# A mixture-of-experts stage: inner layer with its units on partitions, first weights loaded with each block's rows

## The chip, the cores and the metric

One Trainium2 chip, one of its cores. The metric is the device time of one execution in microseconds (us). A core has TensorE (matrix products into PSUM), VectorE (DVE), ScalarE (ACT), GpSimd (POOL) and SyncE (SP), which here only issues DMA transfers. Each runs its own list of instructions in order and waits on semaphores for the others.

## The reference

Two layers of a decoder over 8192 tokens (128 sequences of 64) of 128 numbers. Each layer adds to x an attention, a cross attention and a mixture of experts. The two mixtures, cut to what matters:

```python
# layer 0: 8 experts, 2 picks a token, inner width 256, biases, a capacity per expert
h  = gelu(einsum('ecd,edf->ecf', buf, w1) + b1[:, None, :])
eo = einsum('ecf,efd->ecd', h, w2) + b2[:, None, :]
# layer 1: 16 experts, 4 picks a token, inner width 176, no biases, and a shared expert
g, u = einsum('th,eih->tei', x, gate_proj), einsum('th,eih->tei', x, up_proj)
y = einsum('tei,ehi,te->th', silu(g) * u, down_proj, combine_w)
y = y + silu(x @ shared_gate_w.T) * (x @ shared_up_w.T) @ shared_down_w.T
```

All numbers are 32-bit floats.

## The kernel before

Six stages follow each other: attention, cross attention, mixture (layer 0), attention, cross attention, mixture (layer 1). `routed_experts` builds both mixtures; `gated` is true for the second.

A mixture has three phases. In the first, tokens are routed in 8 batches; POOL writes each token's normalised row, with its number in a 129th column, into a DRAM table sorted by expert (`moe_slots`, line 1440). In the last, the weighted results of each token are read back and added to x. Between them stands the loop over blocks that the change concerns: NB blocks of 128 rows, 136 in the first mixture and 272 in the second, each belonging to one expert. Which expert a block has is known only at run time: VectorE writes tables of offsets (`row_at`, `weights_at`, and `bias_at` in the first mixture), and each engine that needs one loads it into a register (`value_load`).

The loop is written out by hand, engine by engine. For block b:

- SP (`load_sp`, lines 1500 to 1506) waits until a slot of the ring `XS` (8 slots) is free, which VectorE's copy `target_dve` (line 1596) tells, and until the load of block b - 4 has landed. It loads the row offset into a register and issues one DMA of 128 rows.
- TensorE turns the rows (line 1512), so that the 128 features lie on partitions, and ScalarE copies them out of PSUM (`xT`, line 1548).
- TensorE makes the inner layer (`gate_up_pe`, line 1521): the stationary operand is `xT`, the moving one the expert's weights in SBUF at a register's offset, 256 columns in the first mixture, 352 (gate and up) in the second. Tokens are on partitions, inner units along the free axis.
- First mixture: VectorE adds the bias (line 1560), ScalarE makes the gelu (1553). Second: ScalarE makes the silu of the gate (1567), VectorE multiplies with up (1574).
- TensorE turns the inner values, in two pieces of 128 and the rest (`turn_h_pe`, 1531), and VectorE copies them out (`hT_dve`, 1583 and 1586), so that the inner units lie on partitions.
- TensorE makes the outer layer, two products added up in PSUM (`down_pe`, 1540). VectorE (1602, with a bias) or, in the second mixture, ScalarE (1609) copies the result to SBUF, and POOL scatters its rows to DRAM (1617).

The engines run at a distance: in round u TensorE turns the rows of block u, turns the inner values of block u - 3, makes the outer layer of block u - 4 and the inner layer of block u - 1 (`GU, TURN_H, DOWN = 1, 3, 4`), and then loads the weight offset of block u (line 1515).

All weights are put into SBUF at the start. The second mixture's are turned by TensorE and copied into `moe1_experts` by VectorE and ScalarE (`hidden_turns`, lines 1943 on).

Of the kernel before, what the change touches and what calls it, by code (L numbers as in the profile page):

```python
# [1160 lines left out]
def routed_experts(st, tag, w, experts, picks, hidden, gated, scales_count, capacity=None, out_dram=None):  # L1161
# [11 lines left out]
    WIDTH = 2 * hidden if gated else hidden  # L1173
    STRIDE = w.stride
    XS_RING, Y_RING, YL_RING, H_RING, FLIGHT, BODY, ROWS_RING, NTH = 8, 8, 4, 4, 4, 8, 3, 34
    GU, TURN_H, DOWN = 1, 3, 4
    rows_dram = nc.dram_tensor(f"{tag}_slots", [SPARE + E * 128, ROW], FP32).ap()
    y_dram = nc.dram_tensor(f"{tag}_results", [TOKENS * K + E * 128, DIM], FP32).ap()
    with ExitStack() as mem:
# [22 lines left out]
        weights_at, row_at = sb("weights_at", [1, NB], INT32), sb("row_at", [1, NB], INT32)  # L1202
        if not gated:
            bias = sb("bias", [128, E, 3 * 128])
            bias_at = sb("bias_at", [1, NB], INT32)
        XS = sb("XS", [128, XS_RING, ROW])
        xT = sb("xT", [128, 2, 128])
        if gated:
            G = sb("G", [128, 2, hidden])
            SG, SH = sb("SG", [128, 512]), sb("SH", [128, SHARED, 512])  # L1210
        H = sb("H", [128, H_RING, hidden])
# [6 lines left out]
    GU_BANK, HT_BANK, Y_BANK = 2, 4, 6  # L1218
# [9 lines left out]
    gu_ready, h_summed, h_ready = sem("gu_ready"), sem("h_summed"), sem("h_ready")  # L1228
    h_turned, hT_copied, y_ready, y_copied = sem("h_turned"), sem("hT_copied"), sem("y_ready"), sem("y_copied")
# [216 lines left out]
    def tables_dve(dve):  # L1446
# [31 lines left out]
        link(dve.tensor_scalar(weights_at[:, :], expert_f[:, :], float(STRIDE), None, ALU.mult))  # L1478
        if not gated:
            link(dve.tensor_scalar(bias_at[:, :], expert_f[:, :], 384.0, None, ALU.mult))  # L1480
# [4 lines left out]
    PADS_AT, TABLES = 3, 7 + 2 * STEPS + 4 * (NB // NTH) + (3 if gated else 4)  # L1485
# [14 lines left out]
    def load_sp(sp, b):  # L1500
        i, x = divmod(b, BODY)
        c = x % FLIGHT
        after(sp, block_loaded[c], 16 * (2 * i + x // FLIGHT))
        after(sp, target_ready, b - XS_RING + 1)
        at = sp.value_load(row_at[0:1, b:b + 1], min_val=0, max_val=SPARE + (E - 1) * 128)
        sp.dma_start(XS[:, x % XS_RING, :], rows_dram[bass.ds(at, 128), :]).then_inc(block_loaded[c], 16)

    def turn_x_pe(pe, b):
        i, x = divmod(b, BODY)
        pe.wait_ge(block_loaded[x % FLIGHT], 16 * (2 * i + x // FLIGHT + 1))  # L1510
        after(pe, x_copied, b - 1)
        pe.transpose(PS[:, XT_BANK + x % 2, 0:128], XS[:, x % XS_RING, 0:DIM], st.ident[:, :]).then_inc(x_turned, 1)

# [10 lines left out]
    PIECES = [(0, 128), (128, hidden - 128)]  # L1524

    def turn_h_pe(pe, b):
        i, x = divmod(b, BODY)
        after(pe, h_ready, b + 1)
        after(pe, hT_copied, len(PIECES) * (b - 1) if gated else b - 1)
        for p, (first, size) in enumerate(PIECES):  # L1530
            mm = pe.transpose(PS[0:size, HT_BANK + x % 2, 128 * p:128 * p + 128],
                              H[:, x % H_RING, first:first + size], st.ident[:, :])
        mm.then_inc(h_turned, 1)

    def down_pe(pe, b, at):
        x = b % BODY
        after(pe, hT_copied, len(PIECES) * (b + 1) if gated else b + 1)
        after(pe, y_copied, b - 1)
        for p, (_, size) in enumerate(PIECES):
            mm = pe.matmul(PS[:, Y_BANK + x % 2, 0:DIM], HT[0:size, x % 2, 128 * p:128 * p + 128],  # L1540
                           w.experts[0:size, bass.ds(at + (WIDTH + 128 * p), DIM)], start=(p == 0), stop=(p == 1))
        mm.then_inc(y_ready, 1)
# [7 lines left out]
    def gelu_act(act, b):  # L1550
        i, x = divmod(b, BODY)
        after(act, h_summed, b + 1)
        act.activation(H[:, x % H_RING, :], H[:, x % H_RING, :], ACT.Gelu).then_inc(h_ready, 1)

    def bias_dve(dve, b):
        i, x = divmod(b, BODY)
        at = expert_at(dve, bias_at, b, 384)
        after(dve, gu_ready, b + 1)
        after(dve, h_turned, b - H_RING + 1)
        dve.tensor_tensor(out=H[:, x % H_RING, :], in0=PS[:, GU_BANK + x % 2, 0:WIDTH],  # L1560
                          in1=bias_rows[:, bass.ds(at, hidden)], op=ALU.add).then_inc(h_summed, 1)

    def silu_act(act, b):
        x = b % BODY
        after(act, gu_ready, b + 1)
        after(act, h_ready, b - 1)
        act.activation(G[:, x % 2, :], PS[:, GU_BANK + x % 2, 0:hidden], ACT.Silu).then_inc(h_summed, 1)  # L1567

    def gated_dve(dve, b):
        x = b % BODY  # L1570
        after(dve, h_summed, b + 1)
        after(dve, gu_ready, b + 1)
        after(dve, h_turned, b - H_RING + 1)
        dve.tensor_tensor(out=H[:, x % H_RING, :], in0=PS[:, GU_BANK + x % 2, hidden:WIDTH], in1=G[:, x % 2, :],  # L1574
                          op=ALU.mult).then_inc(h_ready, 1)

    def hT_dve(dve, b):
        i, x = divmod(b, BODY)
        after(dve, h_turned, b + 1)
        after(dve, y_ready, b - 1)  # L1580
        if gated:
            for p, (_, size) in enumerate(PIECES):
                dve.tensor_copy(HT[0:size, x % 2, 128 * p:128 * p + 128],
                                PS[0:size, HT_BANK + x % 2, 128 * p:128 * p + 128]).then_inc(hT_copied, 1)
        else:
            dve.tensor_copy(HT[:, x % 2, :], PS[:, HT_BANK + x % 2, 0:256]).then_inc(hT_copied, 1)
# [12 lines left out]
    def y_dve(dve, b):  # L1599
        x = b % BODY  # L1600
        at = expert_at(dve, bias_at, b, 384)
        dve.tensor_tensor(out=Y[:, x % Y_RING, :], in0=PS[:, Y_BANK + x % 2, 0:DIM],
                          in1=bias_rows[:, bass.ds(at + hidden, DIM)], op=ALU.add).then_inc(y_copied, 1)

    def y_act(act, b):
        x = b % BODY
        act.wait_ge(y_ready, b + 1)
        y_free(act, b)
        act.activation(Y[:, x % Y_RING, :], PS[:, Y_BANK + x % 2, 0:DIM], ACT.Copy).then_inc(y_copied, 1)  # L1609
# [42 lines left out]
    if not gated:  # L1652
        bias_rows = bias[:, :, :].rearrange("p e f -> p (e f)")

# [4 lines left out]
    def pe(eng, start=None, start_count=0):  # L1659
# [12 lines left out]
        for u in range(NB + DOWN):  # L1672
            if exists(u):
                turn_x_pe(eng, u)
            if exists(u - TURN_H):
                turn_h_pe(eng, u - TURN_H)
            if exists(u - DOWN):
                down_pe(eng, u - DOWN, at.pop(u - DOWN))
            if exists(u - GU):
                gate_up_pe(eng, u - GU, at[u - GU])  # L1680
# [3 lines left out]
    def act(eng):  # L1684
# [10 lines left out]

        for u in range(NB + DOWN):
            if gated and exists(u - DOWN):
                y_act(eng, u - DOWN)
# [7 lines left out]
    def dve(eng):  # L1706
# [10 lines left out]
        if not gated:  # L1717
            eng.wait_ge(bias_loaded, 32)

        for u in range(NB + DOWN):  # L1720
            if exists(u - TURN_H):
                hT_dve(eng, u - TURN_H)
            if exists(u - DOWN):
                target_dve(eng, u - DOWN)
                if not gated:
                    y_dve(eng, u - DOWN)
            if exists(u - GU):
                (gated_dve if gated else bias_dve)(eng, u - GU)
# [23 lines left out]
    def sp(eng, start, start_count, bias_drams=()):  # L1752
        eng.wait_ge(start, start_count)
        for src, part in zip(bias_drams, (slice(0, hidden), slice(hidden, hidden + DIM))):
            eng.dma_start(bias[:, :, part], src.partition_broadcast(128)).then_inc(bias_loaded, 16)
# [23 lines left out]
def build(nc, a, out, stages=6):  # L1779

    ctx = ExitStack()
    with ctx:
# [49 lines left out]
        w2.stride = 512  # L1832
# [10 lines left out]
        w5.stride = 2 * INNER + 2 * 128  # L1843
# [8 lines left out]
        w2.experts = first_layer.enter_context(nc.sbuf_tensor("moe0_experts", [128, 8 * 512], FP32))  # L1852
# [63 lines left out]
        rounded = sem("rounded")  # L1916

# [25 lines left out]
        def hidden_turns(raw, at, which, wait):  # L1943
            for e in range(FULL):
                turn(raw[:, e, :], by_expert5[:, e, at:at + 128], wait=wait if e == 0 else ())
            for c in range(REM):
                turn(raw[:, FULL + c, :], by_expert5[:, 2 * c:2 * c + 2, at + 128:at + INNER],
# [3 lines left out]
        hidden_turns(rawg, 0, 0, ())  # L1951
        for e in range(FULL):
            turn(rawd[:, e, 0:128], by_expert5[:, e, 2 * INNER:2 * INNER + 128])
            turn(rawd[:, e, 128:INNER], by_expert5[0:REST, e, 2 * INNER + 128:2 * INNER + 256])
        for c in range(SHARED):
            turn(rawsd[:, 128 * c:128 * c + 128], w5.shared[:, 2, c, :])
        hidden_turns(rawu, INNER, 1, [(up_loaded, 16 * 5)])
# [35 lines left out]
        ZEROS = len(zero_list)  # L1993
# [5 lines left out]
        def _(sp):  # L1999
# [44 lines left out]
            sp.dma_start(by_expert[:, :, 0:256], a["L0_ffn_w1"].rearrange("e d f -> d e f")).then_inc(w2_loaded, 16)  # L2044
            for f in range(2):
                sp.dma_start(by_expert[:, :, 256 + 128 * f:384 + 128 * f],
# [15 lines left out]
            sp.wait_ge(arranged, 8)  # L2062

# [26 lines left out]
        def _(pool):  # L2090
# [53 lines left out]
            for n, part in enumerate(parts):  # L2144
                if n == 1:
                    pool.wait_ge(w2_loaded, 16 * 13)
# [35 lines left out]
        def _(dve):  # L2182
            for t in zero_list:
                ap = t[tuple(slice(None) for _ in t.shape)]
                dve.memset(ap, 0.0).then_inc(zeroed, 1)
            dve.wait_ge(zeroed, ZEROS)
# [17 lines left out]
            for n, (norm, part) in enumerate(zip(norms, parts)):  # L2204
# [4 lines left out]
                if n == 2:  # L2209
                    dve.wait_ge(w2_loaded, 16 * 13)  # L2210
# [51 lines left out]
```

## Time and profile before

| | |
|---|---|
| median of 3 runs | 3926.37 us (3923.22 to 3929.27) |
| profiled execution: time | 3921.42 us |
| its span, first to last instruction | 3919.3 us |
| mean granted TensorE clock | 0.91 |

The rows further down are from that execution; its span is 2.1 us shorter than its time. An L with a number is a line of the kernel. DVEq and SPq are the sequencers of VectorE and SP: register loads, waits and the issue of DMAs, which are not counted as busy. A wait is put down to what came last.

### The profile page before, as it was taken

How to read it: one execution, taken by the hardware profiler on the slowest of the kernel's cores; microseconds unless marked ns; L12 is line 12 of the kernel's file. 1: busy time of each engine (PE TensorE's matmuls, PEld its weight loads, DVE VectorE, ACT ScalarE, POOL GpSimd, SP SyncE). 2: the span in 40 equal slices, each digit the busy share in tenths (PEclk: the TensorE clock that was granted, in tenths of full speed). 3: DMA queues.
4: the chain of work that ended last, by engine and by line, in shares of the span. 5: the costliest groups of instructions: out<-in, count | busy, mean ns of one | idle time of the engine just before them, and what ended most of it. 6: DMA issues, size and time to landing. Idle time of an engine off the chain costs nothing.

```text
span 3919.3 us, 83259 instructions
## 1 busy us (share of the span) xinstructions
PE 3190.1 (81%) x24994; PEld 2414.8 (62%) x24994; DVE 2605.3 (66%) x7115; ACT 1756.8 (45%) x3917; POOL 1353.9 (35%) x1454
## 2 busy tenths in 40 slices
PE   5999799999999999636972999899985554999990
PEld 4666677777787777524551777666663332677760
DVE  6777677767767766543657777689985666444448
ACT  3555455555555555422335444345553221444448
POOL 1222000000000000375541444366655666455550
PEclk9999899999999999758995999899997777999995
DMA  6000000000000000112222000000001112222227
GB/s 160 12 13 11 7 5 4 3 3 4 4 3 4 4 4 1 36 60 68 74 73 77 1 0 0 12 21 24 21 12 35 47 48 67 72 77 76 77 72 214
DMA packets 179430, 147.55 MB, mean 38 GB/s; under 512 B 42417, under 2 KB 155009, under 8 KB 179073
## 3 DMA queue, kind: packets, MB, share of 16 engines
q1 hardware_dynamic: 153856, 92.67, 8.7%
q0 software_dynamic: 25344, 52.15, 4.0%
q8 instruction: 104, 1.70, 0.2%
q14 instruction: 126, 1.02, 0.1%
HBM read 85.25 MB, written 59.47 MB: 37 GB/s over the span
## 4 chain that ended last, share of the span: by engine, by line
PE 59%; DVE 19%; issue 10%; POOL 4%; DVEq 3%; ACT 3%; DMA 2%; SPq 0%; ACTq 0%; POOLq 0%
PE PS L599 6%; PE PS L1521 6%; PE PS L639 5%; PE PS L1540 4%; PE PS L611 4%; POOL moe_slots L1440 4%; PE PS L629 4%; PE PS L203 2%; PE PS L227 2%; PE PS L935 2%; PE PS L213 2%; PE PS L948 2%; DVEq L1515 2%; PE PS L178 2%; PE PS L621 2%
## 5 line engine op out<-in xcount | busy, mean ns | idle before, releaser
L1617 POOL DMA_INDIRECT moe_results<-moe_Y,moe_target x408 | 392.8, 963 | 356.0 <-ACT moe_Y L1609 206.8
L1440 POOL DMA_INDIRECT moe_slots<-moe_rows,moe_where x384 | 374.5, 975 | 203.1 <-issue 113.4
L814 POOL TENSOR_TENSOR cross_rows_now<-cross_rows_now,cross_gain 128x512 f32<-128x512 f32 x32 | 40.6, 1270 | 1055.6 <-DVE cross_rows_now L737 1055.6
L747 DVE TENSOR_REDUCE cross_top<-PS 128x4 f32<-128x512 f32 x256 | 176.6, 690 | 327.7 <-PE PS L611 326.7
L639 PEld LDWEIGHTS PS<-cross_B,cross_CT 128*128 128x128 f32 x2048 | 253.9, 192 | 105.4 <-issue 102.9
L1521 PE MATMUL PS<-moe_experts,moe_xT 128*128 x816 | 318.2, 472 | 0.0
L639 PE MATMUL PS<-cross_B,cross_CT 128*128 128x128 f32 x2048 | 274.5, 277 | 45.3 <-ACT cross_CT L699 44.9
L1540 PE MATMUL PS<-moe_experts,moe_HT 128*128 (+1 forms) x1632 | 306.0, 294 | 0.2
L599 PEld LDWEIGHTS PS<-cross_KVT,cross_A 128*128 128x128 f32 x2048 | 250.4, 193 | 82.2 <-ACT cross_QA L680 81.1
L599 PE MATMUL PS<-cross_KVT,cross_A 128*128 128x128 f32 x2048 | 283.4, 283 | 0.7 <-ACT cross_KVT L676 0.7
L687 ACT ACTIVATE cross_PT<-PS 128x512 f32<-128x512 f32 x256 | 152.8, 597 | 283.2 <-PE PS L621 283.2
L611 PE MATMUL PS<-cross_KVT,cross_QA 128*128 128x128 f32 x2048 | 273.9, 277 | 1.3 <-ACT cross_QA L680 0.7
L1574 DVE TENSOR_TENSOR moe_H<-PS,moe_G 128x176 f32<-128x176 f32 x272 | 92.9, 342 | 268.3 <-ACT moe_G L1567 268.3
L1146 POOL TENSOR_TENSOR linear_Q_own<-linear_Q,own 128x256 f32<-128x256 f32 x256 | 163.3, 667 | 301.9 <-ACT linear_K L1019 218.0
L295 ACT ACTIVATE l_E<-l_E 128x512 f32<-128x512 f32 x256 | 161.6, 631 | 229.5 <-DVE l_E L358 227.8
L629 PE MATMUL PS<-cross_PT,cross_KV 128*128 128x512 f32 x512 | 263.1, 596 | 0.0
L1540 PEld LDWEIGHTS PS<-moe_experts,moe_HT 128*128 128x128 f32 (+1 forms) x1632 | 233.7, 189 | 35.9 <-issue 0.8
L611 PEld LDWEIGHTS PS<-cross_KVT,cross_QA 128*128 128x128 f32 x2048 | 250.6, 193 | 2.9 <-DVE cross_E L752 1.3
L692 ACT ACTIVATE cross_E<-cross_E 128x512 f32<-128x512 f32 x256 | 161.3, 630 | 149.7 <-DVE cross_E L752 148.6
L454 POOL TENSOR_TENSOR l_K_own<-l_K,own 128x512 f32<-128x512 f32 x128 | 132.1, 1039 | 264.0 <-ACT l_K L285 182.8
L352 DVE TENSOR_REDUCE l_top<-PS 128x8 f32<-128x512 f32 x256 | 174.5, 682 | 53.5 <-PE PS L203 53.0
L291 ACT ACTIVATE l_PT<-PS 128x512 f32<-128x512 f32 x256 | 152.4, 595 | 119.7 <-PE PS L213 118.8
(302 smaller groups left out, 7516.1 us busy)
## 6 DMA issues: line engine op xcount, KB each, us to landing
moe_XS<-moe_slots SPq DMA_DIRECT2D x408, 64.5 KB
moe_YL<-moe_results SPq DMA_DIRECT2D x64, 256.0 KB, 3.0
moe_YL<-moe_results SPq DMA_DIRECT2D x64, 128.0 KB, 2.0
moe_results<-moe_Y,moe_target POOLq DMA_INDIRECT x408
moe_slots<-moe_rows,moe_where POOLq DMA_INDIRECT x384, 2.3
craw<-in_ctx SPq DMA_DIRECT2D x32, 128.0 KB, 2.7
cross_C<-in_ctx SPq DMA_DIRECT2D x64, 64.0 KB, 2.3
l_cn<-in_ctx SPq DMA_DIRECT2D x16, 256.0 KB, 2.7
```

The costliest lines, as they stand in the source:

```text
L295: act.activation(E[:, k % E_RING, :], E[:, k % E_RING, :], ACT.Exp, scale=exp_scale).then_inc(exp_ready, 1)
L352: dve.tensor_reduce(out=eight(top[:, k % 2, :]), in_=logits(k), axis=AX.X, op=ALU.max).then_inc(top_ready, 1)
L599: mm = pe.matmul(bank[:, :, odd, :], w.A[:, 2 * (q - 1) + hh, :], lat[:, :, odd, :], start=True, stop=True)
L611: mm = pe.matmul(PS[:, S_BANK + r, 128 * p:128 * p + 128], QA[:, par, b, h:h + 2, :].rearrange("p h q -> p (h q)"), KVT[:, par, b, :], sta ...
L629: pe.matmul(PS[:, O_BANK + k % 2, :], KV[:, par, b, :], PT[:, k % 2, :], start=True, stop=True)\
L639: mm = pe.matmul(PS[:, OUT_BANK, 0:128], CT[:, par, h, :], w.B[:, h, :], start=(h == 0), stop=(h == HEADS - 1))
L747: dve.tensor_reduce(out=top[:, k % 2, :], in_=by_head(PS[:, S_BANK + k % 2, :]), axis=AX.X, op=ALU.max)\
L1146: ins = eng.tensor_tensor(out=Q_own[:, k % OWN_RING, x, :].rearrange("p (h q) -> p h q", h=4), in0=Q[:, par, 2 * r + x, j, :].unsqueeze(1) ...
L1440: pool.indirect_dma_start(out=rows_dram[:, :], out_offset=bass.IndirectOffsetOnAxis(ap=where[:, g % ROWS_RING, j, k:k + 1], axis=0), in_=r ...
L1521: pe.matmul(PS[:, GU_BANK + x % 2, 0:WIDTH], xT[:, x % 2, :], w.experts[:, bass.ds(at, WIDTH)], start=True, stop=True).then_inc(gu_ready, 1)
L1540: mm = pe.matmul(PS[:, Y_BANK + x % 2, 0:DIM], HT[0:size, x % 2, 128 * p:128 * p + 128], w.experts[0:size, bass.ds(at + (WIDTH + 128 * p), ...
L1617: pool.indirect_dma_start(out=y_dram[:, :], out_offset=bass.IndirectOffsetOnAxis(ap=target[:, x % Y_RING:x % Y_RING + 1], axis=0), in_=Y[: ...
```

## The change

The inner layer changes its operands: the expert's weights become the stationary operand and the turned rows the moving one, so the inner units come out on partitions, as the outer layer wants them. The turning of the inner values and its copies are dropped. The second mixture makes three products (up's first 128 units; gate's first 128; the 48 left of both, with 16 columns of zeros between them), the first mixture two. The outer layer runs three rounds behind instead of four.

The inner layer's weights are no longer in SBUF. SP loads them for each block beside its rows, from the input in the first mixture (128 rows of 256 numbers) and from a DRAM table in the second (128 rows of 368 numbers), into a ring of 8. The table is written by one DMA at the start, ahead of the first context loads. The row offset and the weight offset are two register loads. TensorE's turn of the rows waits for both transfers.

In the first mixture the inner bias goes into ScalarE's gelu, which loads an offset of its own; in the second, silu and product are made in two pieces, and the output copy moves from ScalarE to VectorE.

```diff
-    GU, TURN_H, DOWN = 1, 3, 4
+    GU, DOWN = 1, 3
+        hidden_w = sb("hidden_w", [128, XS_RING, w.hidden_width])
...
     def load_sp(sp, b):
         i, x = divmod(b, BODY)
         c = x % FLIGHT
-        after(sp, block_loaded[c], 16 * (2 * i + x // FLIGHT))
+        after(sp, block_loaded[c], 32 * (2 * i + x // FLIGHT))
         after(sp, target_ready, b - XS_RING + 1)
         at = sp.value_load(row_at[0:1, b:b + 1], min_val=0, max_val=SPARE + (E - 1) * 128)
         sp.dma_start(XS[:, x % XS_RING, :], rows_dram[bass.ds(at, 128), :]).then_inc(block_loaded[c], 16)
+        at = sp.value_load(hidden_at[0:1, b:b + 1], min_val=0, max_val=(E - 1) * DIM)
+        sp.dma_start(hidden_w[:, x % XS_RING, :], w.hidden_dram[bass.ds(at, DIM), :]).then_inc(block_loaded[c], 16)
...
     def turn_x_pe(pe, b):
-        pe.wait_ge(block_loaded[x % FLIGHT], 16 * (2 * i + x // FLIGHT + 1))
+        pe.wait_ge(block_loaded[x % FLIGHT], 32 * (2 * i + x // FLIGHT + 1))
...
-    def gate_up_pe(pe, b, at):
+    def gate_up_pe(pe, b):
-        after(pe, h_ready if gated else h_summed, b - 1)
-        pe.matmul(PS[:, GU_BANK + x % 2, 0:WIDTH], xT[:, x % 2, :], w.experts[:, bass.ds(at, WIDTH)],
-                  start=True, stop=True).then_inc(gu_ready, 1)
+        after(pe, h_ready, 2 * (b - 1))
+        for n, (first, width) in enumerate(w.hidden_parts):
+            bank = (UP0_BANK if gated and n == 1 else HIDDEN_BANK) + x % 2
+            mm = pe.matmul(PS[0:width, bank, 128 * n:128 * n + 128],
+                           hidden_w[:, x % XS_RING, first:first + width], xT[:, x % 2, :], start=True, stop=True)
+        mm.then_inc(gu_ready, 1)
-    def turn_h_pe(pe, b):
...
     def gelu_act(act, b):
-        act.activation(H[:, x % H_RING, :], H[:, x % H_RING, :], ACT.Gelu).then_inc(h_ready, 1)
-    def bias_dve(dve, b):
...
+        at = act.value_load(hidden_bias_at[0:1, b:b + 1], min_val=0, max_val=2 * (E - 1))
+        after(act, gu_ready, b + 1)
+        after(act, y_ready, b - 1)
+        for n in range(2):
+            act.activation(HT[:, x % 2, 128 * n:128 * n + 128], PS[:, HIDDEN_BANK + x % 2, 128 * n:128 * n + 128], ACT.Gelu,
+                           bias=hidden_bias[:, bass.ds(at + n, 1)]).then_inc(h_ready, 1)
     def silu_act(act, b):
-        act.activation(G[:, x % 2, :], PS[:, GU_BANK + x % 2, 0:hidden], ACT.Silu).then_inc(h_summed, 1)
+        act.activation(G[:, x % 2, 0:128], PS[:, HIDDEN_BANK + x % 2, 0:128], ACT.Silu).then_inc(silu_done, 1)
+        act.activation(G[OTHERS, x % 2, 128:256], PS[64:64 + hidden - 128, HIDDEN_BANK + x % 2, 256:384], ACT.Silu)\
+           .then_inc(silu_done, 1)
     def gated_dve(dve, b):
+        after(dve, y_ready, b - 1)
+        for n, (part, bank, up_at) in enumerate(((FIRST, UP0_BANK, 128), (OTHERS, HIDDEN_BANK, 256))):
+            dve.wait_ge(silu_done, 2 * b + n + 1)
+            dve.tensor_tensor(out=HT[part, x % 2, 128 * n:128 * n + 128], in0=PS[part, bank + x % 2, up_at:up_at + 128],
+                              in1=G[part, x % 2, 128 * n:128 * n + 128], op=ALU.mult).then_inc(h_ready, 1)
-    def hT_dve(dve, b):
-    def y_act(act, b):
...
     def y_dve(dve, b):
+        if gated:
+            dve.tensor_copy(Y[:, x % Y_RING, :], PS[:, Y_BANK + x % 2, 0:DIM]).then_inc(y_copied, 1)
...
+        dve.memset(hidden5[:, :, INNER:GATE_REST], 0.0).then_inc(zeroed, 1)
-            sp.dma_start(by_expert[:, :, 0:256], a["L0_ffn_w1"].rearrange("e d f -> d e f")).then_inc(w2_loaded, 16)
...
             sp.wait_ge(arranged, 8)
+            sp.dma_start(w5.hidden_dram.rearrange("(e d) f -> d e f", d=128), hidden5[:, :, :]).then_inc(w5_stored, 16)
...
             if stages > 1:
                 cross.sp(sp, att0.done, att0.done_count)
+            sp.wait_ge(w5_stored, 16)
```

Not shown: the biases of the first mixture are loaded in a new layout, three DMAs instead of two, before its routing ends, and the tables get one more row of offsets.

## Rows read from the trace of the kernel before

**Rows 1.** The page: TensorE's busy time, share of the span, instructions.

```profile
PE 3190.1 (81%) x24994; PEld 2414.8 (62%) x24994; DVE 2605.3 (66%) x7115; ACT 1756.8 (45%) x3917; POOL 1353.9 (35%) x1454
```

**Rows 2.** Stretches (us): busy PE, PEld, DVE, ACT, POOL; granted clock, DMA share, GB/s.

```profile
1850.00:1950.00 100.00, 90.09 (x493) 59.19 (x493) 60.84 (x220) 31.98 (x110) 52.64 (x55) 1.00 0.26 74
...
3436.00:3536.00 100.00, 100.00 (x515) 71.03 (x514) 44.96 (x228) 43.59 (x172) 55.08 (x57) 1.00 0.26 77
...
3818.00:3919.00 101.00, 0.00 (x0) 0.00 (x0) 81.80 (x128) 79.48 (x256) 0.96 (x1) 0.51 0.71 209
```

**Rows 3.** Chain of waits, second mixture's loop: start us, us, what.

```profile
3561.98 0.79 PE PS L1521 x2
3562.77 0.11 PE PS L1512
3562.88 0.22 PE PS L1531 x2
3563.10 0.64 PE PS L1540 x4
```

**Rows 4.** Chain of waits, first mixture's loop, 1902 to 1906 us.

```profile
by line: DVEq L1515 35.4%; issue 22.9%; DVE moe_HT L1586 16.6%; DVE moe_Y L1602 14.6%; DVE moe_target L1596 4.1%; DVEq L1602 3.2%; DVE moe_H L1560 3.1%; DVEq L1560 2.3%; DVEq L25 2.1%
...
1902.58 0.29 DVE moe_Y L1602
...
1904.36 0.29 DVE moe_Y L1602
```

**Rows 5.** SP's waits, second mixture's loop: us in total, times, longest us.

```profile
SPq L25 <- DVE moe_target L1596: 160.1, 264, 0.8
```

**Rows 6.** SP's waits, first mixture's loop.

```profile
SPq L25 <- DVE moe_target L1596: 86.1, 128, 1.0
```

**Rows 7.** Chain of waits at the start of the second mixture's loop.

```profile
3333.20 0.28 SPq L1505
...
3333.92 0.36 SPq L1506
...
3334.33 0.27 SPq L1505
...
3335.04 1.81 DMA moe_XS<-moe_slots
```

**Rows 8.** Instructions by line: ns min/median/max, first and last start us.

```profile
L1505 SPq TENSOR_LOAD <-moe_row_at x408: 262/270/396, 1792.5 to 3804.5; - x136
...
L1506 SPq DMA_DIRECT2D moe_XS<-moe_slots x408: 337/338/450, 1793.2 to 3805.2; - x136
...
L1626 SPq DMA_DIRECT2D moe_YL<-moe_results x128: 319/320/433, 2050.6 to 3910.5; - x128
```

**Rows 9.** Chain of waits of the whole span.

```profile
2048.31 2.23 DMA moe_results<-moe_Y,moe_target
...
3337.37 1.17 PE PS L1521 x2
...
3818.09 2.23 DMA moe_results<-moe_Y,moe_target
```

**Rows 10.** The page, DMA issues: count, KB each, us to landing.

```profile
moe_YL<-moe_results SPq DMA_DIRECT2D x64, 256.0 KB, 3.0
```

**Rows 11.** Stretch in the second mixture's routing: columns as in rows 2.

```profile
3030.10:3033.00 2.90, 2.90 (x24) 2.75 (x24) 0.00 (x0) 2.90 (x5) 2.22 (x3) 1.00 0.16 53
```

**Rows 12.** Groups by shape, 3350 to 3800 us: busy us, mean ns.

```profile
L1574 DVE TENSOR_TENSOR moe_H<-PS,moe_G 128x176 f32<-128x176 f32 x256 | 87.4, 342 | 247.4 <-ACT moe_G L1567 247.4
L1567 ACT ACTIVATE moe_G<-PS 128x176 f32<-128x176 f32 x257 | 81.5, 317 | 87.5 <-PE PS L1521 87.5
...
L1609 ACT ACTIVATE moe_Y<-PS 128x128 f32<-128x128 f32 x256 | 70.9, 277 | 166.0 <-PE PS L1540 166.0
```

**Rows 13.** DMA rates over the first 100 us in 40 slices; VectorE's first context rows.

```profile
GB/s 0 249 288 291 293 288 286 375 388 305 287 189 265 320 321 264 185 128 37 64 175 331 297 220 83 199 17 0 0 0 0 7 0 0 55 60 7 0 0 7
...
66.72 0.28 DVE L1883 BATCH_NORM_STATS2 c_stats<-craw 128x6 f32<-128x128 f32 x1
```

More of the change, by code:

```diff
@@ L1515, in expert_at @@
         return eng.value_load(table[0:1, b:b + 1], min_val=0, max_val=(E - 1) * step)
-    def gate_up_pe(pe, b, at):
+    FIRST, OTHERS = slice(0, 128), slice(0, hidden - 128)
+    def gate_up_pe(pe, b):
         x = b % BODY
         after(pe, x_copied, b + 1)
-        after(pe, h_ready if gated else h_summed, b - 1)
-        pe.matmul(PS[:, GU_BANK + x % 2, 0:WIDTH], xT[:, x % 2, :], w.experts[:, bass.ds(at, WIDTH)],
-                  start=True, stop=True).then_inc(gu_ready, 1)
-    PIECES = [(0, 128), (128, hidden - 128)]
-    def turn_h_pe(pe, b):
[L1527 to L1533, printed above, removed]
+        after(pe, h_ready, 2 * (b - 1))
[4 more added lines that the diff above has]
+        mm.then_inc(gu_ready, 1)
     def down_pe(pe, b, at):
         x = b % BODY
-        after(pe, hT_copied, len(PIECES) * (b + 1) if gated else b + 1)
+        after(pe, h_ready, 2 * b + 2)
         after(pe, y_copied, b - 1)
-        for p, (_, size) in enumerate(PIECES):
-            mm = pe.matmul(PS[:, Y_BANK + x % 2, 0:DIM], HT[0:size, x % 2, 128 * p:128 * p + 128],
-                           w.experts[0:size, bass.ds(at + (WIDTH + 128 * p), DIM)], start=(p == 0), stop=(p == 1))
+        for n, part in enumerate((FIRST, OTHERS)):
+            mm = pe.matmul(PS[:, Y_BANK + x % 2, 0:DIM], HT[part, x % 2, 128 * n:128 * n + 128],
+                           w.experts[part, bass.ds(at + DIM * n, DIM)], start=(n == 0), stop=(n == 1))
         mm.then_inc(y_ready, 1)
@@ L1550, in gelu_act @@
     def gelu_act(act, b):
[L1551 to L1561 removed]
+        x = b % BODY
+        at = act.value_load(hidden_bias_at[0:1, b:b + 1], min_val=0, max_val=2 * (E - 1))
[4 more added lines that the diff above has]
+                           bias=hidden_bias[:, bass.ds(at + n, 1)]).then_inc(h_ready, 1)
     def silu_act(act, b):
@@ L1694, in act @@
                 shared_act(eng, g)
+        if not gated:
+            eng.wait_ge(bias_loaded, 48)
+            eng.wait_ge(tables, TABLES)
         for u in range(NB + DOWN):
-            if gated and exists(u - DOWN):
-                y_act(eng, u - DOWN)
             if exists(u):
@@ L1717, in dve @@
         if not gated:
-            eng.wait_ge(bias_loaded, 32)
+            eng.wait_ge(bias_loaded, 48)
         for u in range(NB + DOWN):
-            if exists(u - TURN_H):
-                hT_dve(eng, u - TURN_H)
             if exists(u - DOWN):
                 target_dve(eng, u - DOWN)
[L1725 to L1728, printed above, removed]
+                y_dve(eng, u - DOWN)
+            if gated and exists(u - GU):
+                gated_dve(eng, u - GU)
         for n in range(TILES):
@@ L1753, in sp @@
         eng.wait_ge(start, start_count)
-        for src, part in zip(bias_drams, (slice(0, hidden), slice(hidden, hidden + DIM))):
-            eng.dma_start(bias[:, :, part], src.partition_broadcast(128)).then_inc(bias_loaded, 16)
+        if not gated:
+            for n in range(2):
+                eng.dma_start(hidden_bias[:, :].rearrange("p (e n) -> p e n", n=2)[:, :, n],
+                              bias_drams[0][:, 128 * n:128 * n + 128].rearrange("e p -> p e")).then_inc(bias_loaded, 16)
+            eng.dma_start(out_bias[:, :].rearrange("p (e d) -> p e d", e=E), bias_drams[1].partition_broadcast(128))\
+               .then_inc(bias_loaded, 16)
         pads_sp(eng)
```

90 lines of the change are left out of this document (38 added, 52 removed).

## Prediction

> **What bounds the kernel now.** I read the page first: TensorE is busy 81% of the span [rows 1], but that is an average over six stages, and only two of them change. So I went to the two block loops with the table by stretches [rows 2]. In the second mixture (16 experts, 272 blocks) TensorE is busy 100.00 of 100 us at a granted clock of 1.00. In the first (8 experts, 136 blocks) it is busy 90 of 100 us, VectorE 61.
>
> Next, the chain of waits inside each loop. In the second mixture it stays on TensorE all the time, and one block is four pieces: inner layer 0.79 us, turning the rows 0.11, turning the inner values back 0.22, outer layer 0.64 [rows 3]. From one inner layer to the next it is 1.76 us (3561.98 to 3563.74 with the pieces added). In the first mixture it stays on VectorE and VectorE's sequencer: loading an expert's offset into a register (DVEq L1515) is 35% of it, and from one output row block to the next it is 1.78 us [rows 4].
>
> Then a queue that no busy column counts: SP, which issues each block's loads. It waits 160.1 us over 264 blocks in the second mixture, 0.61 us a block, always for the VectorE copy that frees a ring slot [rows 5]; in the first 86.1 us over 128, 0.67 us [rows 6]. So of a block's 1.76 us SP itself uses 1.15, and of 1.78 us it uses 1.11. SP's slack is 0.6 us a block.
>
> What SP does in this time is seen where it runs without waiting, at the start of a block loop [rows 7]: load the row offset 0.28, register work, issue the DMA 0.36, and the next load begins at 3334.33, 1.13 us after the one before began at 3333.20. Nothing of one load overlaps the next. With the issue at its median of 0.338 [rows 8] this is 1.10 us.
>
> **The change part by part.**
>
> *The second load on SP.* Each block gets another register load, another check of its bounds, another address and another DMA, all on the queue of rows 7. The trace has no SP load of 1472-byte rows. The nearest: issues of 516-byte rows take 337 to 450 ns with a median of 338, of 1024 and 2048-byte rows 319 to 433 ns; the register load takes 262 to 396 ns [rows 8]. Upper bound: 1.10 plus 0.11 for the longest issue and 0.13 for the longest register load, 1.34 us. Lower bound: 0.9 us, if the some 0.2 us between SP's instructions vanished, for which no row speaks; below 0.9 the pieces themselves would have to overlap, and rows 7 show none that do. I take 1.10, the value of the same sequence on the same queue. A block then costs SP 1.15 + 1.10 = 2.25 us in the second mixture and 1.11 + 1.10 = 2.21 in the first. Both are above what any engine needs (below), so SP becomes the bound and its wait for a slot goes away. Late next is the load of every following block, and behind it TensorE's turn of the rows, which now waits for both transfers.
>
> A loop's time is SP's work plus a tail, from the last issue to the last result store. The tail is a transfer (2 to 3 us: 256 KB of larger rows lands 3.0 us after issue [rows 10], 64.5 KB after 1.81 [rows 7]) and one block's way through four engines, some 4 us as an estimate from the pieces in rows 3 and 12; I take 7.
> - First mixture: 136 x 2.21 = 301, and 7, is 308. Before, from the first offset load at 1792.5 [rows 8] to the last store at 2048.3 [rows 9] it was 256. Plus 52.
> - Second mixture: 272 x 2.25 = 612, and 7, is 619. Before, 3333.2 [rows 7] to 3818.1 [rows 9], 485. Plus 134.
>
> Here a rule of the Trainium skill speaks the other way. The rows say that starting one load takes SP 1.10 us, of which the issue is 0.34 [rows 7, 8], against 1.81 us to land. "DMA: Bandwidth & Descriptors", section "Issuing engines are not separate DMA queues", says that the sequencer's time to initiate a DMA is usually small relative to the DMA itself. By that the second load would fit into SP's slack and the time would be that of the first rival below; by the rows it does not.
>
> *TensorE.* The inner layer becomes three products of 128 moving columns (two in the first mixture), and the turning of the inner values, 0.22 us, goes. Products of this size, each with new weights, run at 2.90 us for 24 instructions, two a product, in the always-needed expert's outer layer: 0.12 an instruction at clock 1.00 [rows 11]; in this loop's own outer layer four take 0.64, 0.16 each [rows 3]. Six are thus 0.73 to 0.96 us in place of 0.79 + 0.22 = 1.01. I take 0.85: a block of 1.60 us, a gain of 0.16. At 2.25 us a block none of it reaches the end.
>
> *ScalarE and VectorE.* Second mixture: one silu of 176 columns at 317 ns becomes two of 128 at about 277 (the copy of that size), the output copy of 277 moves to VectorE [rows 12], and VectorE loses its two copies of the turned values but multiplies twice instead of once at 342. About 0.8 us a block on ScalarE, 1.0 on VectorE. First mixture: ScalarE gets an offset load (some 0.6 us of sequencer; SP's takes 0.72 from its start to the DMA's issue, rows 7) and two gelus, some 1.4 us with the row copy; it stands before the wait for the inner layer, and behind it are the gelus and the next block's copy, on which TensorE waits. VectorE drops to one offset load, about 1.1. All are covered by SP's 2.21; without that cover ScalarE's 1.4 us would set the first mixture at about 1.5.
>
> *Bytes.* A block moves 64.5 KB in, 64 out and now 184 more (128 rows of 368 numbers), 320 kB in 2.25 us, 142 GB/s. The combining loop moves 209 GB/s at a DMA share of 0.71 [rows 2]. So transfers are not the bound, and four blocks may be in flight.
>
> *Start.* A store of 3.0 MB of arranged weights goes onto SP's queue ahead of the context's first loads. At 290 GB/s, the level of that stretch, it takes 10 us; VectorE reads the first context rows at 66.7 [rows 13], some 5 us after the store can be issued. I count 5 lost in the first attention, between 0 (a 1 MB preload less ahead of it) and 10. The new bias loads and the zeroing of 16 columns lie under the routing and the weight loads: nothing.
>
> Sum against the profiled execution: 3921.4 + 52 + 134 + 5 = 4112 us. The median of the runs is 5 us above that execution, so 4117.
>
> **The rivals.**
>
> *The second load hides on SP and TensorE's gain shows: faster.* It decides at SP's price for the second load. Under 0.61 us (1.76 - 1.15) nothing is lost, under 0.45 (1.60 - 1.15) the second mixture runs at 1.60 us a block: 272 x 0.16 = 44 us gained. The first would run at about 1.5 instead of 1.78: 39 gained. With 5 lost at the start and 5 for the median, 3921 - 83 + 10 = 3848. For it: SP waits 0.6 us a block now. Against it: rows 7, where the next load begins only when the one before is issued. The rule of the Trainium skill above is this case.
>
> *SP's second load lands just in its slack: no change.* It would need 0.55 to 0.6 us, half of what the same sequence shows; 3926.
>
> *The clock falls: slower still.* TensorE will stand idle some 0.65 us of each block, and it was idle before the loop's first blocks, which ran at the lower level: the inner layer took 1.17 us [rows 9] for 0.79. At that ratio, 1.48, a block of the second mixture needs 2.4 us, past SP's 2.25: 272 x 0.15 = 41 more, 4158. If everything doubled it would be 3.2 us, 258 more, 4375; I take the first, which a row shows. Against it: the first mixture was granted 1.00 with TensorE busy 90 of 100 us [rows 2], and a TensorE that is late has rows waiting in its ring of eight, so it gets busy again.
>
> **How the numbers follow.** SP bounds both loops: 0.78, at 4117. The clock takes it further: 0.10. Hidden load, faster: 0.08. No change: 0.02. The last 0.02 are slower by less than 100 us. So slower by over 0.2% (about what this kernel's measurement can tell from no change) 0.90, within 0.02, faster 0.08. The range: at 1.34 us for the second load 408 x 0.24 = 98 more, 4215, and with some of the clock's cost 4225; with half of SP's gaps gone 41 less, and nothing lost at the start, about 4070, so 4060 with a shorter tail. What is left out is the faster cases, and the worst of the clock: under 2 in 10.
>
> **What would show it.** SP's wait for moe_target falls from 160 and 86 us to almost nothing; two DMA issues a block, 1.1 us apart; TensorE's turn of the rows waits for a DMA in nearly every block, about 0.6 us; the loops last some 308 and 619 us; TensorE's busy share in the second falls from 100% to about 70%. The offset load, the DMA issue and the gaps keep their lengths. I am wrong if SP's two loads begin less than 0.6 us apart, if the loops are bounded by the landing of the weights (waits for a DMA with SP waiting too), or if the granted clock in the loops is well under 1.00.

## The result

| | before | after |
|---|---|---|
| median of 4 runs each, us | 3925.36 (3923.22 to 3929.27) | 4322.2 (4321.99 to 4324.46) |
| span of the profiled execution, us | 3919.3 | 4322.7 |
| mean granted clock | 0.91 | 0.81 |

The ratio is 1.101 (95% interval 1.099 to 1.103): 397 us slower. The forecast was 191 slower, and 4322 lies above its range.

Where the time went is read from the first offset load of each loop and the start of its last result store. First SP's load of the row offset, both loops and the second alone (ns min/median/max, first and last start us):

```profile
L1506 SPq TENSOR_LOAD <-moe_row_at x408: 262/270/422, 1794.9 to 4197.6; - x136
...
L1506 SPq TENSOR_LOAD <-moe_row_at x272: 262/269/422, 3411.8 to 4197.6; - x136
```

And the last stores, from the chain of waits (start us, us, what):

```profile
2119.98 2.22 DMA moe_results<-moe_Y,moe_target
...
4219.88 2.24 DMA moe_results<-moe_Y,moe_target
```

Set against [rows 7 to 9] (loads from 1792.5 and 3333.2, stores at 2048.31 and 3818.09), the 403.4 us of span are: 2.4 before the first loop, 69.3 in it (325.1 for 255.8), 6.9 between the loops, 323.2 in the second (808.1 for 484.9), 1.6 behind it. Forecast were 5, 52, nothing, 134 and nothing. The second loop holds the miss.

The page's slices show what is odd there: TensorE busy to the end, at the lower clock (first line: busy time, as in [rows 1]; then tenths in 40 slices, the granted clock below).

```profile
PE 3511.6 (81%) x25538; PEld 2794.6 (65%) x25538; DVE 2537.3 (59%) x6846; ACT 1814.0 (42%) x4053; POOL 1356.2 (31%) x1454
...
PE   6999799999999984366459998998565599999990
...
PEclk9999899999999995588779998999677655555555
```

By stretches, columns as in [rows 2]:

```profile
1850.00:1950.00 100.00, 69.48 (x397) 59.87 (x397) 19.62 (x88) 38.20 (x132) 41.82 (x44) 0.85 0.41 115
...
3424.00:3524.00 100.00, 99.81 (x376) 84.24 (x376) 29.31 (x136) 28.25 (x103) 32.90 (x34) 0.51 0.42 117
3624.00:3724.00 100.00, 100.00 (x376) 84.77 (x375) 29.34 (x136) 28.21 (x102) 32.90 (x34) 0.50 0.40 110
...
4124.00:4221.00 97.00, 94.94 (x354) 80.05 (x354) 28.17 (x132) 25.99 (x94) 32.91 (x34) 0.50 0.33 94
```

The two loops went different ways. In the first TensorE is busy 69 of 100 us, as a loop bound by SP should look. In the second it is busy 100 of 100 at 0.50, which is the lower level, 1.2 GHz. The chain there stays on TensorE, and one block is 1.58 + 0.21 + 1.15 = 2.94 us. It answers to [rows 3], where the whole loop ran at 1.00:

```profile
3700.48 1.58 PE PS L1529 x6
3702.06 0.21 PE PS L1515
3702.27 1.15 PE PS L1538 x4
```

In the first loop the chain stays on SP. Two issues a block follow each other at 1.09 us, and a block takes from 1901.41 to 1903.67, 2.26 us:

```profile
1901.41 0.26 SPq L1506
...
1902.13 0.34 SPq L1507
...
1902.51 0.27 SPq L1508
...
1903.22 0.34 SPq L1509
...
1903.67 0.26 SPq L1506
```

SP's wait for a ring slot, 86.1 us in [rows 6], has no row left in the first loop. In the second it is still there, as large as in [rows 5]:

```profile
SPq L25 <- DVE moe_target L1581: 167.7, 251, 0.7
```

So in the second loop SP, at 2.26 us of work a block, waits for TensorE, at 2.94.

### The profile page after: what moved, and what is told of

Read it like the earlier page. It is cut to its first block, busy times and chain, and to the rows that moved or that the text cites. A ratio compares the mean times of both kernels' runs of the same rounds, so it can differ in the third digit from the quotient of the medians.

```text
span 4322.7 us, 85320 instructions
## 1 busy us (share of the span) xinstructions
PE 3511.6 (81%) x25538; PEld 2794.6 (65%) x25538; DVE 2537.3 (59%) x6846; ACT 1814.0 (42%) x4053; POOL 1356.2 (31%) x1454
## 3 DMA queue, kind: packets, MB, share of 16 engines
q14 instruction: 140, 1.15, 0.1%
## 4 chain that ended last, share of the span: by engine, by line
PE 61%; DVE 15%; issue 9%; SPq 7%; POOL 4%; ACT 2%; DMA 2%; DVEq 1%; ACTq 0%; POOLq 0%
PE PS L1529 10%; PE PS L1538 7%; PE PS L599 6%; PE PS L639 4%; PE PS L611 4%; POOL moe_slots L1440 3%; PE PS L629 3%; PE PS L203 2%; PE PS L227 2%; PE PS L935 2%; PE PS L948 2%; PE PS L213 2%; PE PS L621 2%; PE PS L178 2%; PE PS L924 2%
## 5 line engine op out<-in xcount | busy, mean ns | idle before, releaser
L1529 PE MATMUL PS<-moe_xT,moe_hidden_w 128*128 128x128 f32 (+1 forms) x2176 | 547.3, 414 | 0.0
L1529 PEld LDWEIGHTS PS<-moe_xT,moe_hidden_w 128*128 128x128 f32 (+1 forms) x2176 | 451.0, 297 | 60.5 <-issue 60.4
L1538 PE MATMUL PS<-moe_experts,moe_HT 128*128 (+1 forms) x1632 | 485.6, 423 | 0.3 <-ACT moe_HT L1554 0.2
L1538 PEld LDWEIGHTS PS<-moe_experts,moe_HT 128*128 128x128 f32 (+1 forms) x1632 | 375.9, 294 | 68.5 <-issue 62.4
L1570 DVE TENSOR_TENSOR moe_HT<-PS,moe_G 128x128 f32<-128x128 f32 (+1 forms) x544 | 139.1, 287 | 446.2 <-ACT moe_G L1561 436.4
L1515 PE MATMUL PS<-ident,moe_XS 128*128 128x128 f32 x408 | 165.5, 406 | 180.6 <-DMA moe_hidden_w<-in_L_ffn_w 137.3
L1561 ACT ACTIVATE moe_G<-PS 128x128 f32<-128x128 f32 x272 | 75.6, 278 | 558.1 <-PE PS L1529 558.1
L1581 DVE COPY moe_target<-moe_XS 128x1 int32<-128x1 int32 x408 | 62.8, 154 | 340.1 <-PE PS L1538 337.2
```

The source lines that it names most:

```text
L1529: mm = pe.matmul(PS[0:width, bank, 128 * n:128 * n + 128], hidden_w[:, x % XS_RING, first:first + width], xT[:, x % 2, :], start=True, sto ...
L1538: mm = pe.matmul(PS[:, Y_BANK + x % 2, 0:DIM], HT[part, x % 2, 128 * n:128 * n + 128], w.experts[part, bass.ds(at + DIM * n, DIM)], start= ...
```

## The experiments

My theory after the first look was that the slow feed holds the clock down block by block; the rival, that the new form's products do. Both fell, as the runs in their order show. All times are us; before and after are as above, e4 had 5 runs and e9 4, the others one each. The us a block are worked out from the first and the last start of TensorE's turn of the rows (over 135 and 271 steps). The clock is that of a stretch of 100 us inside the second loop (of 50 to 60 us for e11). The code cuts show the lines that matter; the counts that the engines wait for, and the zeroing of added rows, change with them.

| kernel | time | loop 1, a block | loop 2, first and last turn | a block | clock |
|---|---|---|---|---|---|
| before | 3925.36 | 1.81 | 3335.8, 3810.1 | 1.75 | 1.00 |
| after | 4322.2 | 2.33 | 3415.8, 4210.5 | 2.93 | 0.50 |
| e1_weights_once | 4193.14 | 1.35 | 3284.1, 4079.1 | 2.93 | 0.50 |
| e2_old_loop_plus_load | 4411.77 | 2.34 | 3415.3, 4295.0 | 3.25 | 0.50 |
| e3_full_rows | 4149.55 | 2.33 | 3410.2, 4038.5 | 2.32 | 0.91 to 1.00 |
| e5_fast_start | 3828.74 | 1.31 | 3281.3, 3716.4 | 1.61 | 1.00 |
| e6_fast_start_full_rows | 3748.48 | 1.31 | 3281.4, 3636.1 | 1.31 | 1.00 |
| e7_old_loop_load_full_rows | 4156.64 | 2.33 | 3416.3, 4042.8 | 2.31 | 1.00 |
| e10_rows_112 | 4147.73 | 2.34 | 3410.2, 4037.0 | 2.31 | 0.91 to 0.95 |
| e11_extra_48_row_product | 4389.47 | 2.32 | 3419.4, 4273.4 | 3.15 | 0.95, then 0.50 |
| e4_old_full_rows | 3866.49 (3864.07 to 3889.11) | 1.80 | 3364.0, 3777.0 | 1.52 | 1.00 |
| e9_old_full_rows_one_offset | 3826.14 (3821.93 to 3830.26) | 1.53 | 3297.7, 3710.4 | 1.52 | 1.00 |

**e1_weights_once**: the changed kernel without the second load from block 8 on.

```diff
...
+        if b >= XS_RING:
+            return
         at = sp.value_load(hidden_at[0:1, b:b + 1], min_val=0, max_val=(E - 1) * DIM)
```

> The changed kernel, but SP loads weights only for the first eight blocks of each mixture; every later block multiplies by what stands in its slot, so the results are those of other experts. SP is back to one load a block, 1.15 us. Theory A, the slow feed is the cause: TensorE is never starved, the second mixture runs at a granted clock of 1.00 and my 1.60 us a block, so its loop lasts 272 x 1.60 + 13 = 448 us instead of about 800, and the kernel takes about 3850. Theory B, the new products themselves keep the clock low: the second mixture stays at 0.50 and 2.94 us a block, 800 us, and the kernel takes about 4260 (only the first mixture gains).

```profile
1850.00:1950.00 100.00, 99.64 (x697) 85.40 (x695) 34.08 (x155) 61.26 (x231) 73.89 (x77) 1.00 0.39 104
3400.00:3500.00 100.00, 100.00 (x376) 84.74 (x375) 29.31 (x136) 28.19 (x102) 33.02 (x35) 0.50 0.16 46
```

The first loop gives back its whole loss and more. The second does not move, 2.93 us a block at 0.50, though nothing but the first 8 blocks was fed slowly. So the second load itself isn't what the second loop paid in every block.

**e2_old_loop_plus_load**: the kernel before with a second register load and DMA on SP. It brings rows of the context into memory that nothing reads.

```diff
+        at = sp.value_load(row_f[0:1, b:b + 1].bitcast(INT32), min_val=0, max_val=(E - 1) * DIM)
...
+        sp.dma_start(to, st.hidden_dram[bass.ds(at, DIM), 0:WROW]).then_inc(block_loaded[c], 16)
```

> The kernel before, with the second register load and the second DMA added to each block (context rows, into memory that nothing reads; TensorE's turn waits for it). It computes all that the reference does. Both theories: SP needs 2.26 us a block in the first mixture, 136 x 2.26 + 7 = 314 us of loop. Theory A (a starved TensorE falls to the low clock and stays there): the second mixture runs at 0.50, bound by TensorE; its block of 1.76 us becomes between 2.6 (ratio 1.48) and 3.5 us, 707 to 950 us of loop, the kernel 4210 to 4450. Theory B (only the new products keep the clock low): the granted clock is near 1.00 and SP bounds it, 272 x 2.26 + 7 = 622 us, the kernel about 4120, which is what I had predicted for the change.

```profile
3700.42 1.47 PE PS L1528 x2
3701.89 0.21 PE PS L1519
3702.10 0.43 PE PS L1538 x2
3702.53 1.15 PE PS L1547 x4
```

The old products run at 0.50 as well, 3.26 us a block. So "only the new products keep the clock low" falls too. Both loops have one thing in common: the outer layer's second product over 48 rows.

**e3_full_rows**: the changed kernel with that product over 128 rows; the 80 added are zeros.

```diff
-        for n, part in enumerate((FIRST, OTHERS)):
+        for n, part in enumerate((FIRST, FIRST)):
```

> The changed kernel, but the second product of the second mixture's outer layer takes 128 rows instead of 48, the added ones zero, so that TensorE never changes the number of rows it uses. Same results. If the low clock holds for the products as such, the block loses only the two changes of rows (1.15 us for four instructions against 0.86 at 0.21 each, and some of the inner layer's 1.58), about 2.4 us a block at 0.50, 653 us of loop instead of 800, the kernel about 4175. If the pauses at these changes are what keeps the clock low, the clock rises at least for stretches and SP bounds the loop at 2.26 us: 622 us, the kernel about 4145.

```profile
3624.00:3724.00 100.00, 72.28 (x480) 63.64 (x480) 36.57 (x174) 35.74 (x130) 41.57 (x43) 0.91 0.54 139
3824.00:3924.00 100.00, 67.93 (x475) 56.51 (x474) 37.05 (x173) 35.57 (x129) 41.56 (x43) 1.00 0.53 139
```

With more to multiply the kernel takes 173 us less than the changed one. TensorE is busy 68 to 72 of 100 us, and SP sets the pace at 2.32 us a block; the chain of waits, here from 3800 to 3810 us, is on SP:

```profile
by line: issue 26.1%; SPq L1508 20.2%; SPq L1507 20.1%; SPq L1506 17.7%; SPq L1509 16.5%; SPq L25 0.7%
```

This is the loop that the prediction described. The clock dips to 0.50 in it 13 times and comes back each time within 8 us. The changed kernel's first loop, which has no product over 48 rows, does the same (hence its 0.85).

What goes with the 48 rows is in the waits of the weight loads (us in total, times, longest us; PEld is TensorE's weight load), first the changed kernel from 3440 to 4200 us:

```profile
PEld PS L1538 <- issue: 58.1, 259, 0.2
PEld PS L1529 <- issue: 57.9, 258, 0.2
```

At each change of the number of rows, 128 to 48 and 48 to 128, the next weights aren't loaded while the last product runs: 0.22 us each, twice a block. In e3 the same view from 3600 to 3900 us has:

```profile
PEld PS L1538 <- issue: 0.9, 4, 0.2
```

The Trainium skill says in "TensorEngine Tiling (Array Packing)", section "Key Properties", that changing the tiling mode drains TensorE; under "Available Configurations" the modes have 128, 64 or 32 rows. It does not say that a plain product over 48 rows changes the mode. If it does, the trace agrees, with 0.22 us a change at this clock.

**e5_fast_start**: e1 with the 8 weight loads issued ahead of the first row load, so that no block of the loop is fed slowly.

```diff
...
+        eng.wait_ge(tables, TABLES)
+        for b in range(XS_RING):
+            weights_sp(eng, b)
```

> As the run with weights loaded once (results of other experts), but those eight weight loads are issued while SP waits for the last scattered rows, so that the loop is fed one load a block, 1.10 us apart, from its first block. Theory C, the start decides: a TensorE that is fed fast reaches 1.00 before the outer layer's 48-row products begin and keeps it, as in the kernel before; the second mixture runs at about 1.60 us a block, 448 us of loop, the kernel about 3840. Theory B, the new products keep the clock low however they are fed: 2.94 us a block at 0.50, the kernel about 4190 again.

```profile
3499.91 0.41 PE PS L1545 x2
3500.33 0.86 PE PS L1536 x6
3501.19 0.11 PE PS L1522
3501.30 0.64 PE PS L1545 x4
```

The same products with the same changes of rows now run at 1.00, 1.61 us a block. So the changes alone don't bring the clock down, as in the kernel before.

What differs is the start. TensorE has waited for its first rows, and in each of the four kernels below the loop begins at 0.50. A few microseconds after the first turn it looks like this (columns as in [rows 2]; before, e5, e1, the changed kernel):

```profile
3342.00:3345.00 3.00, 3.00 (x16) 1.99 (x16) 1.57 (x8) 1.21 (x5) 0.96 (x1) 1.00 0.16 44
3287.00:3290.00 3.00, 3.00 (x22) 2.52 (x21) 1.35 (x8) 1.65 (x6) 1.82 (x2) 1.00 0.29 77
3293.00:3296.00 3.00, 3.00 (x13) 2.55 (x13) 0.92 (x5) 0.83 (x3) 0.97 (x1) 0.50 0.50 128
3422.00:3425.00 3.00, 1.72 (x12) 1.36 (x11) 0.93 (x4) 0.83 (x3) 0.00 (x0) 1.00 0.45 130
```

The kernel before and e5 rise within 6 us of the first turn and stay up. In e1 TensorE waits 1.74, 0.49 and 0.77 us for the weights of the next three blocks, and the clock never rises; nor does it in e2. The changed kernel rises for some 4 us, has such waits too, and is at 0.50 from about 3426 us on. With one run each, e5 against e1 says that the slow feed of the first blocks decides.

**e6_fast_start_full_rows** is e5 with e3's edit.

> The same with 128 rows and zeros in the outer layer's second product (results of other experts). This is what the new form of the inner layer is worth without its second load. Both theories: granted clock near 1.00. The block is bound by TensorE at about 1.25 to 1.35 us (the 1.60 less two changes of rows) or by POOL at 1.27 (0.97 busy and 0.30 between, as in the routing); the second mixture's loop 350 to 375 us against 484 before, the first's about 190 as in the run with weights loaded once, the kernel about 3740 to 3770.

It is the changed loop without its second load and without the changes of rows: 1.31 us a block.

**e7_old_loop_load_full_rows** is e2 with e3's edit in the kernel before.

> The kernel before with the unused second load, and 128 rows in the outer layer's second product. Same results as the reference. If the changes of rows are what holds the low clock, here too it rises as it did in the changed kernel with full rows, and SP bounds both loops at 2.27 us: 324 and about 630 us, the kernel about 4145, the same as with the new inner layer: the new form is then worth nothing under the second load. If the changed kernel's rise came from its new products, the old ones stay at 0.50, about 2.6 to 2.8 us a block, 730 us of loop, the kernel about 4245.

```profile
3600.00:3700.00 100.00, 70.64 (x388) 43.90 (x387) 41.60 (x172) 33.22 (x131) 41.56 (x43) 1.00 0.51 141
```

The old products under the second load are bound by SP too, 7 us from e3. Under this load the new form is worth next to nothing.

**e10_rows_112** and **e11_extra_48_row_product** ask whether it was the small product or the change.

```diff
-        for n, part in enumerate((FIRST, OTHERS)):
+        for n, part in enumerate((FIRST, slice(0, 112) if gated else FIRST)):
```

> The changed kernel with the second outer product of the second mixture over 112 rows in place of 48 (the added 64 are zeros). It asks what holds the low clock: the small product or the change of the number of rows. Theory P (a change of rows makes TensorE pause, and the pauses hold the clock low): the changes 128 to 112 and back are still there, so if they pause as before (about 0.2 us at full clock, 0.35 at half), the second loop stays near 0.50 and 2.94 us a block, about 4320 us. Theory S (the product over 48 rows is too little work): 112 rows are nearly full, the clock rises, the second loop is bound by SP at 2.27 us a block as with 128 rows, about 4150 us. If the pauses themselves are gone from the trace at 112 rows, a risen clock tells nothing between the two.

```diff
-        for n, part in enumerate((FIRST, OTHERS)):
+        for n, part in enumerate((FIRST, FIRST)):
...
+        if gated:
+            mm = pe.matmul(PS[:, Y_BANK + x % 2, 128:256], HT[OTHERS, x % 2, 128:256],
+                           w.experts[OTHERS, bass.ds(at + DIM, DIM)], start=True, stop=True)
```

> The changed kernel with full rows in both outer products, and a third product over 48 rows behind them, into a part of PSUM that nothing reads. All the work of the full-row kernel (4149.55 us) is there, and two changes of rows a block are back. Theory P (pauses at the changes hold the clock low): the second loop falls back to about 0.50, 3.2 to 3.4 us a block (2.94 and one more product at half clock), so 4380 to 4450 us. Theory S (the small product in place of a full one held it low): the clock stays mostly at 1.00 and SP binds at 2.27 us a block, 4150 to 4180 us.

e10 rises, but its pauses are gone, so by its own terms it tells nothing between the two: changing between 128 and 112 rows shows next to no such wait (from 3600 to 4000 us):

```profile
PEld PS L1538 <- issue: 1.3, 6, 0.2
```

e11 does tell. It has all the products of e3 and one more, and falls (stretches; then the waits of the weight loads, 3600 to 4200 us):

```profile
3420.00:3470.00 50.00, 44.72 (x262) 34.83 (x262) 16.95 (x78) 17.31 (x63) 17.64 (x19) 0.95 0.51 136
3470.00:3530.00 60.00, 54.95 (x338) 44.26 (x338) 22.43 (x104) 21.29 (x78) 24.91 (x26) 0.97 0.52 140
3530.00:3580.00 50.00, 47.03 (x224) 40.11 (x223) 14.69 (x68) 14.10 (x51) 17.01 (x18) 0.68 0.48 126
3580.00:3630.00 50.00, 50.00 (x195) 43.27 (x194) 12.89 (x60) 12.44 (x45) 14.01 (x16) 0.50 0.36 97
```

```profile
PEld PS L1541 <- issue: 40.0, 178, 0.2
PEld PS L1529 <- issue: 39.9, 178, 0.2
```

It soon reaches the upper level, where TensorE is not busy all the time, falls between 3530 and 3580 us, and at 0.50 stays there, busy 50 of 50 us. More work did not keep the clock up. What remains is the change itself, with its pauses, or the 48-row product as such; these two always came together in the runs.

But e11 also shows that they don't pin the clock at every fall. It fell three times, at about 3497, 3534 and 3551 us, each time behind a wait of TensorE for SP's loads of over 1 us. From the first two it was back within 4 us, with the changes still in every block; the third lasted to the end of the loop. Within the second fall, behind it, and within the third:

```profile
3535.00:3537.00 2.00, 2.00 (x9) 1.55 (x8) 0.35 (x2) 0.00 (x0) 0.00 (x0) 0.50 0.52 124
3540.00:3544.00 4.00, 4.00 (x30) 3.40 (x29) 1.92 (x9) 1.98 (x8) 1.79 (x2) 1.00 0.45 120
3552.00:3560.00 8.00, 8.00 (x34) 7.10 (x34) 1.74 (x9) 1.73 (x7) 2.69 (x3) 0.50 0.50 127
```

Why the third differed is open.

**e4_old_full_rows** and **e9_old_full_rows_one_offset** put this to use in the kernel before, without the second load. e4 has e3's edit; in e9, VectorE also keeps the register with the inner bias' offset for the outer bias in place of loading it again.

> The kernel before, with the same edit in the outer layer: 128 rows with zeros instead of 48. Same results. In its second mixture TensorE is busy all the time, so whatever it saves comes out at the end until another queue bounds: the outer layer goes from 0.64 to about 0.45 us and the inner layer from 0.79 to about 0.70 if each change of rows costs some 0.1 to 0.2 us; 1.76 us a block becomes 1.35 to 1.50, 70 to 110 us less, the kernel 3815 to 3855. If the rows do not matter, nothing changes: 3926.

```profile
3600.15 0.52 PE PS L1540 x4
3600.68 0.59 PE PS L1521 x2
3601.27 0.15 PE PS L1512
3601.42 0.24 PE PS L1531 x2
```

The ratio to the kernel before is 0.985 (0.983 to 0.986). Against [rows 3] the outer layer takes 0.52 for 0.64 and the inner layer behind it 0.59 for 0.79. The gain is a little under the forecast: 1.52 us a block for the 1.35 to 1.50 expected.

```diff
-        at = expert_at(dve, bias_at, b, 384)
+        at = bias_regs[b] = expert_at(dve, bias_at, b, 384)
...
-        at = expert_at(dve, bias_at, b, 384)
+        at = bias_regs.pop(b)
```

> The kernel before with full rows (which took 0.985 of its time), and in the first mixture VectorE keeps the register with the inner bias's offset for the outer bias three rounds later, instead of loading it again. Same results. The chain of that loop was 35% register loads; without one of two (0.58 us of sequencer, part of it under other work) the block of 1.79 us falls to 1.3 to 1.5, bound then by TensorE or POOL's 1.27: 40 to 65 us less in the first mixture, the kernel 3800 to 3825. If the second load lay wholly under the engine's work, nothing changes: 3866.

The ratio is 0.974 (0.973 to 0.976), the fastest here that computes all of the reference. The first loop goes from 1.81 to 1.53 us a block: the second offset load in [rows 4] did lie on the path. It is just short of the forecast too, 1.53 for 1.3 to 1.5.

## Why the prediction missed

*SP's second load* was right. Forecast: 1.10 us behind the first; measured 1.09. The offset load has a median of 269 ns and the issue 338, as in [rows 8]:

```profile
L1508 SPq TENSOR_LOAD <-moe_hidden_at x408: 263/269/418, 1796.0 to 4198.7; - x136
...
L1509 SPq DMA_DIRECT2D moe_hidden_w<-in_L_ffn_w x136: 337/338/962, 1796.7 to 2111.4; - x136
```

The mean a block is 2.33 us in the first loop for the 2.21 forecast, since the usual block takes 2.26 and some take 2.6 to 3.1; an issue of 0.96 is in one of these, and what lengthens the others is open. 136 times 0.12 is 16 of the 17 us by which that loop exceeds the 308 forecast. The rule of the Trainium skill ("DMA: Bandwidth & Descriptors", section "Issuing engines are not separate DMA queues") says that starting a DMA usually takes little beside the DMA itself. It does not hold here: a load takes 1.09 us of SP for 1.81 to land [rows 7], and without the second loads from block 8 on (e1) the first loop takes 0.98 us a block less.

*TensorE's new form* was right where the clock is 1.00: 0.86 for the six products (0.85 forecast), 1.61 us a block (1.60), in e5. The rival in which the load hides had 3848 for e5's 3828.74, in part by luck: the second loop gains a little less than its 0.16 us a block (1.75 to 1.61), the first much more (1.31 where ScalarE was to set some 1.5). And its condition isn't met in the changed kernel.

*The start*: 2.4 us for the 5 taken, within its bounds.

*The clock* is the step that failed: the rival that has it fall was dismissed and priced too low, and TensorE at 0.50, 2.94 us a block, bounds the second loop in place of SP. It failed in two places. The argument against that rival was that a late TensorE "has rows waiting in its ring of eight, so it gets busy again". It did: the ring is full (SP waits 167.7 us for slots) and TensorE is busy 100 of 100 us. The clock stayed at 0.50 all the same, and without the two changes of rows a block it did not (e3). The row that I leaned on, the first mixture at 1.00 with TensorE busy 90 of 100 us, is of a loop without such changes. And the price was that of one row, 1.17 us for an inner layer at 3337.37 [rows 9], 1.48 times the usual 0.79. But the two are not alike. The loop's first outer layer, and with it the first product over 48 rows, comes only later:

```profile
3341.81 0.80 PE L1540 MATMUL PS<-moe_experts,moe_HT 128*128 x4
```

So the 1.17 holds no change of rows, and the 0.79 does. Without one an inner layer takes 0.59 at 1.00 (e4), and 1.17 is 1.98 times that. At 0.50 throughout, with the change, the same two products take 1.47 (e2), 1.86 times 0.79. A block of the new form takes 2.93 for 1.61, 1.83 times, between the 2.4 that I took and the 3.2 of the doubling. The dismissed end, 4375, was 53 us from the result; the range left it out.

What the clock cost is the changed kernel less e3: 4322.2 - 4149.55 = 173 us. (e3 also lacks the changes of rows, but at 1.00 a block with them takes 1.61 us, e5, so that SP would bound that loop too.) Of the 205 us between forecast and result, that leaves some 32; SP's rate is 16 in the first loop and 272 x (2.32 - 2.25) = 19 in the second. 4149.55 is inside the range.

So the cause in the second loop has two parts, and the experiments took away each alone. Waits for SP keep TensorE from rising to the upper level at the start of the loop (e1 against e5) or go before its fall from there (the changed kernel, e11); changes between 128 and 48 rows go with its not coming back (e3 against the changed kernel, e7 against e2, e11 against e3). Open is whether the pause at the change or the 48-row product itself does it, and why e11 came back twice. The changed kernel's four runs agree (mean clock 0.812 to 0.815); the experiments on it are single runs.

## What to carry to other kernels

- A sequencer that only issues transfers is a resource like an engine: count its own work a block, and a second register-addressed load costs as much as the first.
- When a change makes TensorE wait, price the loop at its lower clock throughout, from rows that ran there, and ask whether it will come back; a full ring and a busy share of 100% don't say so. Here a product padded with zeros to 128 rows was faster (0.985) and took this trap away (e3, e7, one run each).

## What was not expected of the hardware

- TensorE ran at 0.50 with a busy share of 100 of 100 us from about 3426 us to the end of the second loop, some 790 us.
- Going from 128 to 48 rows and back kept the next weights from being loaded ahead: 0.22 us each at 0.50. At 1.00 (e5) the same view has no such row; there, taking out the two changes of a block saved 0.23 us of 1.75 (e4) and 0.30 of 1.61 (e6 against e5). Going from 128 to 112 rows showed next to no such wait (1.3 us in 400).
